# Row norm, gates and the mixture of experts of a Trainium2 kernel, written as one stage instead of two

## The chip, the cores and the metric

The kernel runs on one core of a Trainium2 chip. The metric is the device time of one execution in microseconds (us), from the first to the last instruction of the program. The kernel before was run three times: 1919.68, 1930.69 and 1932.3 us, so its median is 1930.69 us. Each engine of the core (PE is TensorE, DVE is VectorE, ACT is ScalarE, POOL is GpSimd, SP is SyncE, which issues DMAs here) runs its own instruction list in order; they wait for each other by semaphores only.

## The reference, cut to what matters

The input `x` has 8 x 512 rows of 128 numbers. Both parts work on the normalised rows `xn`, and the result is `x + attention(xn) + ffn(xn)`. The change concerns the norm and the second part only:

```python
xn = _layernorm(x, axis=-1)                       # 4096 rows of 128
h = xn @ Wm + bm
t = h.reshape(bs * L_ * H, HD)                    # 8 slots of 16 numbers per row
logits = t @ expert_emb                           # 16 experts
w = jax.nn.softmax(logits, axis=-1)
topw, topi = jax.lax.top_k(w, K)                  # K = 2
hmid = jax.nn.gelu(einsum('td,edi->tei', t, W1) + b1, approximate=False)
eo = einsum('tei,eio->teo', hmid, W2) + b2
comb = (take_along_axis(eo, topi[:, :, None], axis=1) * topw[:, :, None]).sum(axis=1)
ffn = comb.reshape(bs, L_, d) @ Wo + bo
```

The attention part (16 heads, a small network on each score, softmax, two products) is the longer half of the program, and not a line of it is changed.

## The kernel before, in words

The program is three stages in a row, each with its own block of engine programs. No engine begins a stage before all have ended the one ahead.

**Norm and gates** (`norm_and_gates`). All 4096 rows are loaded into `x_all` in four DMAs. DVE takes statistics of all 32 blocks of 128 rows (lines 249 and 250), ACT the square root. Then a loop goes over 8 chunks of 512 rows: DVE normalises a chunk (line 270), PE transposes it (359), ACT copies it out of PSUM to `xT` (329) and SP stores it to DRAM (`xnT_scratch`, which attention reads too). PE multiplies by `Wm` (363), ACT adds the bias (332), PE makes the logits (367). DVE finds the two largest of 16 experts in 13 chained instructions (284 to 304), ACT takes the exponential (337), POOL makes probabilities of it (229), DVE multiplies them by the selection (308), PE transposes these gates (375), ACT copies them (340) and SP stores them (`gT_scratch`). In this stage one engine mostly waits for another.

**Experts** (`experts`). Again 8 chunks of 512 rows, in a loop of two chunks a turn, with the first and the last chunk written out. For a chunk, PE makes `t` in four slot pairs (`slots`, line 635, one chunk ahead) and DVE splits them into `tr` (575 and 578). A chunk has 8 groups g = 0 to 7. Each group has four "ups" of two products (651), each followed by one Gelu of 128x1024 on ACT (559), and two "downs" of four products (661) on the Gelus of the group before. Each down gives one unit, which DVE scales by a gate into `z` (612); a chunk has 16 units. The gates come from DRAM in copies spread over partitions (`gs`, line 492, two 256 KB DMAs a group, up to four groups ahead). The 16 units of a chunk are summed by 32 short products (`merge_experts`, 674) in groups 1 and 2 of the next chunk, DVE copies the sum (593), PE projects it (681) in group 3, and DVE adds the row of `x` and the bias (599). What sets the order on PE in a group is the code of `chunk`: up, up, down, down of the group before, up, up, and then what stands beside (merge in groups 1 and 2, projection in 3, slots in 4 to 7). `p_hid` has two buffers, so an up waits for the Gelu two before it; `p_eo` has two, so a down waits for the unit two before it.

**Attention** starts when the experts have ended.

## Time and profile before

| what | us |
|---|---|
| median of three runs (lowest, highest) | 1930.69 (1919.68, 1932.3) |
| the profiled execution, its own time | 1939.73 |
| its span, first to last instruction | 1937.9 |
| norm and gates, with the end of the stage | 0 to 139.9 |
| experts, start to the first up | 139.9 to 166.3 |
| experts, from the first up | 166.3 to 519.9 |
| attention | 519.9 to 1937.9 |

The profiled execution took 9.0 us longer than the median of the runs. The page of the profile gives the busy time of each engine over the span, a strip of 40 slices with the granted TensorE clock, DMA queues, the chain of work that ended last, and the costliest groups. The trace behind it answers for a window, an engine or a line; rows of it are shown below with all that the forecast uses.

### The profile page before, as it was taken

How to read it: one execution, taken by the hardware profiler on the slowest of the kernel's cores; microseconds unless marked ns; L12 is line 12 of the kernel's file. 1: busy time of each engine (PE TensorE's matmuls, PEld its weight loads, DVE VectorE, ACT ScalarE, POOL GpSimd, SP SyncE). 2: the span in 40 equal slices, each digit the busy share in tenths (PEclk: the TensorE clock that was granted, in tenths of full speed). 3: DMA queues.
4: the chain of work that ended last, by engine and by line, in shares of the span. 5: the costliest groups of instructions: out<-in, count | busy, mean ns of one | idle time of the engine just before them, and what ended most of it. 6: DMA issues, size and time to landing. Idle time of an engine off the chain costs nothing.

```text
span 1937.9 us, 57352 instructions
## 1 busy us (share of the span) xinstructions
PE 1650.8 (85%) x23504; PEld 921.5 (48%) x23504; DVE 1144.8 (59%) x2646; ACT 1058.5 (55%) x1967; POOL 520.3 (27%) x410
## 2 busy tenths in 40 slices
PE   2435998898658999999899889999999999998997
PEld 1211222223245456556645655664565566456545
DVE  5862445444236666666666666666666666666654
ACT  1214778788215565456556555655654555565564
POOL 0100000000123342343334234333433432352330
PEclk8556999999768999999999999999999999999999
DMA  2013333333245545554654555365455546545551
GB/s 68 32 41 99 117 119 110 131 116 126 90 134 160 183 125 155 172 174 116 175 178 130 147 180 172 114 180 180 128 157 170 168 115 182 177 130 140 185 154 28
DMA packets 244846, 264.55 MB, mean 137 GB/s; under 512 B 116352, under 2 KB 191744, under 8 KB 244480
## 3 DMA queue, kind: packets, MB, share of 16 engines
q1 hardware_dynamic: 244608, 261.14, 44.7%
q8 instruction: 178, 2.92, 0.6%
q14 instruction: 60, 0.49, 0.1%
HBM read 134.98 MB, written 92.54 MB: 117 GB/s over the span
## 4 chain that ended last, share of the span: by engine, by line
PE 51%; ACT 9%; DVE 6%; issue 4%; DMA 2%; POOL 1%; SPq 1%; DVEq 0%; ACTq 0%; POOLq 0%
PE p_up L1432 13%; PE p_gap L1345 9%; PE p_gap L1368 6%; PE p_gap L1386 6%; PE p_gap L1329 5%; PE p_down L1411 5%; ACT hid L1156 4%; ACT pr L1145 4%; PE p_gap L1443 3%; DVE std L1178 3%; PE p_gap L1398 2%; ACT L1156 2%; DVE pT L1235 1%; DMA rsb<-r_scratch 1%; DVE pr L1260 1%
## 5 line engine op out<-in xcount | busy, mean ns | idle before, releaser
L1156 ACT ACTIVATE hid<-p_up,cols 128x160 f32<-128x160 f32 (+31 forms) x512 | 331.1, 697 | 464.5 <-PE p_up L1432 463.7
L1121 POOL TENSOR_TENSOR pr<-xa,ker_mask 128x32 f32<-128x32 f32 (+31 forms) x256 | 333.8, 1316 | 439.2 <-DMA xa<-s_scratch 326.6
L1145 ACT ACTIVATE pr<-pr,nmx 128x80 f32<-128x80 f32 (+31 forms) x512 | 256.3, 502 | 97.0 <-DVE nmx L1260 96.9
L559 ACT ACTIVATE e_hid<-e_phid,b1c 128x1024 f32<-128x1024 f32 x256 | 265.9, 1114 | 70.8 <-PE e_phid L651 70.8
L1178 DVE TENSOR_SCALAR std<-p_gap 128x512 f32<-128x512 f32 (+1 forms) x352 | 210.5, 637 | 155.1 <-PE p_gap L1345 154.3
L1235 DVE COPY pT<-p_gap 128x512 f32<-128x512 f32 x320 | 214.4, 687 | 97.1 <-PE p_gap L1368 93.8
L1345 PE MATMUL p_gap<-kk,raw 64*128 64x384 f32 (+3 forms) x1024 | 233.0, 486 | 45.0 <-DVE std L1178 22.4
L1368 PE MATMUL p_gap<-a_ident,pr 128*128 128x128 f32 x1280 | 196.2, 284 | 25.6 <-DVE std L1178 13.9
L1260 DVE CUSTOM_DVE_ANT_0 pr<-p_down,pr 128x80 f32<-128x80 f32 (+31 forms) x512 | 199.3, 426 | 28.8 <-PE p_down L1411 25.5
L1432 PE MATMUL p_up<-ker_rows,w_up 32*64 32x16 f32 (+31 forms) x4096 | 182.2, 412 | 30.8 <-ACT hid L1156 30.6
L1368 PEld LDWEIGHTS p_gap<-a_ident,pr 128*128 128x128 f32 x1280 | 141.9, 143 | 119.9 <-issue 63.8
L1096 POOL TENSOR_TENSOR raw<-raw,rot 128x512 f32<-128x512 f32 x64 | 81.6, 1275 | 421.5 <-DMA rot<-raw_sin 421.4
L612 DVE SCALAR_TENSOR_TENSOR z<-p_eo,b2c,gs 128x512 f32<-128x512 f32 x128 | 96.1, 751 | 159.2 <-PE p_eo L661 80.8
L1386 PEld LDWEIGHTS p_gap<-pT,vv 128*64 128x64 f32 x5120 | 157.4, 139 | 40.9 <-DVE std L1178 27.5
L1411 PE MATMUL p_down<-hid,w_down 64*32 64x16 f32 (+31 forms) x4096 | 175.1, 399 | 1.4 <-DVE nmx L1260 1.4
L1386 PE MATMUL p_gap<-pT,vv 128*64 128x64 f32 x5120 | 166.4, 225 | 9.5 <-DVE std L1178 6.1
L1432 PE MATMUL p_up<-xa,w_up 32*64 32x16 f32 (+31 forms) x4096 | 170.2, 388 | 0.0
L1345 PEld LDWEIGHTS p_gap<-kk,raw 64*128 64x128 f32 x1024 | 103.8, 195 | 135.7 <-issue 55.6
L1329 PE MATMUL p_gap<-a_xT,wqkv 128*128 128x128 f32 x1024 | 147.5, 291 | 12.8 <-DMA a_xT<-xnT_scratch 10.3
L1329 PEld LDWEIGHTS p_gap<-a_xT,wqkv 128*128 128x128 f32 x1024 | 127.5, 197 | 40.4 <-issue 13.1
L651 PE MATMUL e_phid<-tr,w1r 64*128 64x512 f32 x512 | 110.2, 476 | 42.4 <-ACT e_hid L559 38.8
L661 PE MATMUL p_eo<-e_hid,w2p 128*32 128x512 f32 x1024 | 139.8, 669 | 2.0 <-ACT e_hid L559 2.0
(98 smaller groups left out, 1605.3 us busy)
## 6 DMA issues: line engine op xcount, KB each, us to landing
s_scratch<-std SPq DMA_DIRECT2D x112, 512.0 KB, 3.8
gs<-gT_scratch SPq DMA_DIRECT2D x128, 256.0 KB
rot<-raw_sin SPq DMA_DIRECT2D x256, 128.0 KB, 2.5
s_scratch<-std SPq DMA_DIRECT2D x64, 384.0 KB, 3.5
rsb<-r_scratch SPq DMA_DIRECT2D x128, 128.0 KB, 3.3
xa<-s_scratch SPq DMA_DIRECT2D x8, 512.0 KB, 5.5
xa<-s_scratch SPq DMA_DIRECT2D x8, 496.0 KB, 4.4
xa<-s_scratch SPq DMA_DIRECT2D x8, 480.0 KB, 4.5
```

What stands on the lines that cost most here:

```text
L559: nc.scalar.activation(hid[:, j % AB], p_hid[:, j % HB], ACT.Gelu, bias=b1c[:, ep:ep + 1])\
L1121: nc.gpsimd.tensor_tensor(pr[:, 2 * s:2 * s + 2, w], xa[:, s % RING, :, wx], ker_mask[:, :, wx], ALU.add)\
L1145: nc.scalar.activation(pr[:, t, keys(ib, t)], pr[:, t, keys(ib, t)], ACT.Exp, scale=-1.0, bias=nmx[:, t:t + 1], accum_out=sums[:, t:t + 1] ...
L1156: nc.scalar.activation(hid[:, t // 2 % 2, two, 0:n_keys], p_up[:, two, 0:n_keys], ACT.Gelu, bias=cols[:, 3:4]).then_inc(gelu_done, 1)
L1178: nc.vector.tensor_scalar(std[:, slot, 0:2 * heads * n].rearrange("p (i r n) -> p r i n", r=2, n=n)[:, r], two[r].ps[:, 0:heads * n].rearr ...
L1235: nc.vector.tensor_copy(pT[:, kb, :, 4 * TQ * four:4 * TQ * (four + 1)], bank.ps.rearrange("p (i h) -> p h i", h=H)).then_inc(bank.read, 1)
L1329: last_mm = nc.tensor.matmul(bank.ps[:, i * P:(i + 1) * P], wqkv[:, m * P:(m + 1) * P], xT[:, ib, :], start=True, stop=True)
L1345: mm = nc.tensor.matmul(two[r].ps[:, i * n:(i + 1) * n], raw[rows, c, :], kk[rows, c, 0:n], start=True, stop=True)
L1368: last_mm = nc.tensor.transpose(bank.ps[:, i * P:(i + 1) * P], pr[:, GT * G + 4 * four + i, c0:c0 + P], ident[:])
L1386: last_mm = nc.tensor.matmul(bank.ps[HD * r:HD * r + HD, i * GQ:(i + 1) * GQ], vv[:, kb, h * HD:(h + 1) * HD], pT[:, kb, h, :], start=(kb ...
L1411: last_mm = nc.tensor.matmul(p_down[to:to + 2 * H, t, 0:n_keys], w_down[r:r + HH].rearrange("p c h -> p (c h)"), hid[r:r + HH, s % 2, i, 0 ...
L1432: mm = nc.tensor.matmul(p_up[q:q + HH, i, 0:n_keys], w_up[r:r + PE_ROWS, kind].rearrange("p c n -> p (c n)"), rows[r:r + PE_ROWS, t, windo ...
```

## The change

Norm, gates and experts become one stage, `norm_and_experts`, whose code is fully written out (no loops at run time). The work for the gates of chunk n+1 and for the norm of chunk n+2 stands between the expert units of chunk n. `xT` stays in SBUF in two buffers; the loads of `xnT_scratch`, of the tiled `Wm` and of the rows of `x` in the experts are gone (POOL makes the tiled copy, and adds the bias to `x_all` in place). Constants have semaphores of their own, and eight copies of `W1` and the Gelu bias are issued by ACT. The reads of PSUM that ACT did for the gates are DVE's now. Line numbers in this section are those of the changed kernel.

The core of the diff, the order that the changed code gives to each engine:

```diff
+        LOADS = ((0, KC), (KC, EARLY), (EARLY, 16), (16, 24), (24, BLOCKS))
...
-        @block.sync   # norm_and_gates: store xT and gates; experts: load xT, gates, rows
+            store_xT(0)
+            for n in range(CHUNKS):
+                store_gates(n)
+                for g in range(GROUPS_E):
+                    load_gates(n, g)
+                    if g == 1 and n + 1 < CHUNKS:
+                        store_xT(n + 1)
+                    if g == 6 and n:
+                        store_rows(n - 1)
...
+        @block.scalar
+            deviations(0, 0, EARLY)
+            exponentials(0)
+            for n in range(CHUNKS):
+                for g in range(GROUPS_E):
+                    for q in range(EU):
+                        nc.scalar.activation(hid[:, j % AB], p_hid[:, j % HB], ACT.Gelu, bias=b1c[:, ep:ep + 1])\
+                            .then_inc(gelu_done, 1)
+                    if g == (0 if n else 1) and n + 1 < CHUNKS:
+                        exponentials(n + 1)
+                    if g == 1 and n == 0:
+                        deviations(1, EARLY, BLOCKS)
...
+        @block.vector
+            statistics(0, (0, 1))
+            deviations(0, 0, EARLY)
+            normalise(0)
+            xT_read(0, p_eo[:, 0, :])
+            normalise(1)
+            hT_read(0, p_eo[:, 1, :])
+            split_weights()
+            split_slots(0, 0)
+            largest(0, p_eo[:, 0, :])
+            for part in range(3):
+                gates(0, part)
+            xT_read(1, p_c[:])
+            split_slots(0, 1)
+            for part in range(3, GATE_PARTS):
+                gates(0, part)
+            gT_read(0, p_eo[:, 1, :])
+            split_slots(0, 2)
+            hT_read(1, p_c[:])
+            split_slots(0, 3)
+            largest(1, p_c[:])
+            statistics(1, (2, 3, 4))
...
+            def beside(n, u):                      # after unit u of chunk n
+                if n and u == 3:
+                    read_merged(n - 1)
+                if n and u == 5:
+                    add_rows(n - 1)
+                if n + 1 < CHUNKS:
+                    for part in (GATES_AT if n else GATES_FIRST).get(u, ()):
+                        gates(n + 1, part)
+                    if u >= 7 and u % 2 == 1 and u <= 13:
+                        split_slots(n + 1, (u - 7) // 2)
+                    if u == 7:
+                        gT_read(n + 1, p_c[:])
...
+                if n + 2 < CHUNKS:
+                    if u == 8:
+                        normalise(n + 2)
+                    if u == 9:
+                        xT_read(n + 2, p_c[:])
+                    if u == 11:
+                        hT_read(n + 2, p_c[:])
+                    if u == 13:
+                        largest(n + 2, p_c[:])
+            GATES_AT = {0: (0, 1), 1: (2,), 2: (3, 4), 3: (5,), 4: (6, 7), 5: (8,), 6: (9, 10, 11)}
...
+        @block.tensor
+            def beside(n, g):                      # after the ups of group g of chunk n
+                if n == 0:
+                    if g == 0:
+                        slots(0, 1)
+                        project_heads(1, p_c[:])
+                        slots(0, 2)
+                    if g == 1:
+                        slots(0, 3)
+                        logits(1, p_c[:])
+                elif g in (1, 2):
+                    merge_experts(n - 1, 2 * g - 2)
+                    merge_experts(n - 1, 2 * g - 1)
+                elif g == 3:
+                    project(n - 1)
+                if n + 1 < CHUNKS:
+                    if g >= 4:
+                        slots(n + 1, g - 4)
+                    if g == 4:
+                        transpose_gates(n + 1, p_c[:])   # waits for gate_ready, and xf_ready (n > 0)
+                if n + 2 < CHUNKS:
+                    if g == 5:
+                        transpose_rows(n + 2, p_c[:])    # waits for gT_ready
+                    if g == 6:
+                        project_heads(n + 2, p_c[:])
+                    if g == 7:
+                        logits(n + 2, p_c[:])
```

The parts 0 to 11 of `gates` are the instructions of lines 288 to 308 of the kernel before: part 3 is two (sum and reciprocal), each other is one. `largest` is lines 284 and 285.

**ACT, after the Gelus of group 0 of a chunk** (`e_hid` is the Gelu, `ex` the exponential). Before, a chunk of the experts is Gelus only:

```order
L559 ACTIVATE e_hid<-e_phid,b1c 128x1024 [waits e_consts]
L559 ACTIVATE e_hid<-e_phid,b1c 128x1024 [waits up_done] x3
L559 ACTIVATE e_hid<-e_phid,b1c 128x1024 [waits up_done,down_done]
```

Now, in chunk 1:

```order
L378 ACTIVATE e_hid<-p_hid,b1c 128x1024 [waits up_done] x3
L364 ACT_TABLE_LOAD [waits diff_ready]
L364 ACTIVATE ex<-logit 128x512 [waits n_prob_ready]
L378 ACT_TABLE_LOAD [waits up_done]
L378 ACTIVATE e_hid<-p_hid,b1c 128x1024 [waits down_done]
```

One exponential and two table loads stand between two Gelus, once in each of chunks 1 to 6; chunk 0 has them after group 1, with a square root behind them.

**DVE, around the units 6 to 9 of a chunk** (`z` is a unit, `tr` the split of the slots). Before (the written-out chunk 0; the other chunks are alike):

```order
L612 SCALAR_TENSOR_TENSOR z<-p_eo,b2c,gs 128x512 [waits down_done,gs_loaded3]
L612 SCALAR_TENSOR_TENSOR z<-p_eo,b2c,gs 128x512 [waits down_done]
L575 TENSOR_SCALAR tr<-p_m,bm_rep,e_parts 128x512 [waits t_psum]
L578 SCALAR_TENSOR_TENSOR tr<-p_m,bm_rep,tr 128x512 [waits tr_hi]
L612 SCALAR_TENSOR_TENSOR z<-p_eo,b2c,gs 128x512 [waits down_done,gs_loaded0]
```

Now, in chunk 1 (`t`, `first`, `n_gate` are steps of the gates, `xn` the normalised rows):

```order
L602 SCALAR_TENSOR_TENSOR z<-p_eo,b2c,gs 128x512 [waits merged,down_done,gs_loaded3]
L496 TENSOR_TENSOR t<-t,red 128x512 [waits n_step]
L499 TENSOR_TENSOR first<-first,t 128x512 [waits n_step]
L503 TENSOR_TENSOR n_gate<-n_prob,first 128x512 [waits n_prob_ready,n_step]
L602 SCALAR_TENSOR_TENSOR z<-p_eo,b2c,gs 128x512 [waits merged,down_done]
L513 TENSOR_SCALAR tr<-p_m,bm_rep,e_parts 128x512 [waits t_psum,up_done]
L516 SCALAR_TENSOR_TENSOR tr<-p_m,bm_rep,tr 128x512 [waits tr_hi]
L450 COPY n_gT<-p_c 128x512 [waits gT_psum,gT_stored]
L602 SCALAR_TENSOR_TENSOR z<-p_eo,b2c,gs 128x512 [waits merged,down_done,gs_loaded0]
L432 TENSOR_SCALAR xn<-x_all,n_small 128x128 [waits xT_psum]
L432 TENSOR_SCALAR xn<-x_all,n_small 128x128 x3
```

Three gate steps stand between the two units of group 3, and a copy and four normalising instructions behind them.

**PE, end of group 4 of a chunk** (`p_hid` is an up, `p_m` the slots, `p_c` with `n_gate` the transposed gates). Before:

```order
L635 MATMUL p_m<-e_xT,wm_rep 128x512 [waits e_xT_loaded,tr_ready]
L651 MATMUL e_phid<-tr,w1r 128x512 [waits e_gelu_done,tr_ready]
L651 MATMUL e_phid<-tr,w1r 128x512
L651 MATMUL e_phid<-tr,w1r 128x512 [waits e_gelu_done]
```

Now, in chunk 1:

```order
L641 MATMUL p_m<-n_xT,wm_rep 128x512 [waits xT_ready,tr_ready]
L633 MATMUL p_c<-n_ident,n_gate 128x128 [waits gate_ready,xf_ready]
L633 MATMUL p_c<-n_ident,n_gate 128x128 x3
L662 MATMUL p_hid<-tr,w1r 128x512 [waits e_gelu_done]
L662 MATMUL p_hid<-tr,w1r 128x512
L662 MATMUL p_hid<-tr,w1r 128x512 [waits e_gelu_done]
```

Behind the slots of groups 4, 5, 6 and 7 now stand the transposes of the gates, the transposes of the rows, the product with `Wm` and the logits, each waiting for DVE, and ahead of the next group's ups.

## Rows read from the trace of the kernel before

**Rows 1.** The page, DMA issues: KB each, median us from issue to landing.

```profile
s_scratch<-std SPq DMA_DIRECT2D x64, 384.0 KB, 3.5
```

**Rows 2.** Windows: busy us (x instructions) by engine, PEclk, DMA share, GB/s.

```profile
0.00:139.90 139.90, 48.21 (x144) 28.69 (x144) 98.45 (x192) 29.69 (x41) 10.87 (x13) 0.64 0.14 46
...
166.30:519.90 353.60, 307.77 (x1912) 96.76 (x1912) 150.16 (x200) 267.15 (x257) 10.24 (x8) 0.93 0.32 109
519.90:1937.90 1418.00, 1286.52 (x21440) 794.09 (x21440) 888.07 (x2244) 761.70 (x1669) 498.86 (x388) 0.97 0.52 153
```

**Rows 3.** Timeline: start, us, engine, line, what [idle before <-releaser].

```profile
5.40 0.29 DVE L249 BATCH_NORM_STATS2 stats<-x_all  x1 [5.40 <-DMA x_all<-in_L_attn_x]
...
19.25 0.28 DVE L250 BATCH_NORM_STATS2 stats<-x_all 128x6 f32<-128x128 f32 x1
...
21.84 1.11 DVE L270 TENSOR_SCALAR xn<-x_all,n_small 128x128 f32<-128x128 f32 x4
...
23.10 1.08 PE L359 MATMUL n_pT<-n_ident,xn 128*128 128x128 f32 x4 [23.10 <-DVE xn L270]
...
25.05 2.05 PE L363 MATMUL n_pH<-n_xT,n_wm 128*128 128x512 f32 x2 [0.86 <-ACT n_xT L329]
...
33.42 0.62 ACT L337 ACTIVATE ex<-logit 128x512 f32<-128x512 f32 x1
```

**Rows 4.** Groups by line, DVE, 20 to 140: busy, mean ns | idle.

```profile
L304 DVE TENSOR_TENSOR first<-first,t 128x512 f32<-128x512 f32 x8 | 5.5, 692 | 0.3
```

**Rows 5.** Timeline, the experts before their steady run.

```profile
149.25 2.07 PE L635 MATMUL p_m<-e_xT,wm_rep 128*128 128x512 f32 x2 [12.55 <-DMA bm_rep<-in_L_ffn_bm]
151.45 0.81 DVE L575 TENSOR_SCALAR tr<-p_m,bm_rep,e_parts 128x512 fp32r<-128x512 f32 x1 [15.98 <-PE p_m L635]
...
165.04 1.22 DVE L588 TENSOR_TENSOR w1r<-w1f,w1r 128x1024 fp32r<-128x1024 f32 x1
...
175.56 0.75 DVE L612 SCALAR_TENSOR_TENSOR z<-p_eo,b2c,gs 128x512 f32<-128x512 f32 x1 [9.30 <-PE p_eo L661]
...
182.88 4.13 ACT L559 ACTIVATE e_hid<-e_phid,b1c 128x1024 f32<-128x1024 f32 x4 [0.87 <-PE e_phid L651]
```

**Rows 6.** Timeline, one group of the experts, with slots beside.

```profile
247.28 0.73 PE L651 MATMUL e_phid<-tr,w1r 64*128 64x512 f32 x4
247.82 4.13 ACT L559 ACTIVATE e_hid<-e_phid,b1c 128x1024 f32<-128x1024 f32 x4 [0.86 <-PE e_phid L651]
...
247.94 1.12 PE L635 MATMUL p_m<-e_xT,wm_rep 128*128 128x512 f32 x2
...
249.99 0.50 PE L651 MATMUL e_phid<-tr,w1r 64*128 64x512 f32 x2 [0.49 <-ACT e_hid L559]
...
250.42 1.92 PE L661 MATMUL p_eo<-e_hid,w2p 128*32 128x512 f32 x16
```

**Rows 7.** Timeline, PE, downs of one group and merges of the next.

```profile
260.44 3.52 PE L661 MATMUL p_eo<-e_hid,w2p 128*32 128x512 f32 x16
...
264.56 1.92 PE L674 MATMUL p_c<-z,merge 128*32 128x512 f32 x16
```

**Rows 8.** Windows in the experts, columns as in rows 2.

```profile
261.00:264.00 3.00, 3.00 (x18) 0.50 (x10) 0.00 (x0) 0.93 (x1) 0.00 (x0) 0.55 0.52 197
```

**Rows 9.** Timeline of DVE, the first units of three chunks.

```profile
224.02 1.61 DVE L612 SCALAR_TENSOR_TENSOR z<-p_eo,b2c,gs 128x512 f32<-128x512 f32 x2 [7.51 <-PE p_c L674]
...
265.69 1.61 DVE L612 SCALAR_TENSOR_TENSOR z<-p_eo,b2c,gs 128x512 f32<-128x512 f32 x2 [7.54 <-PE p_c L674]
...
305.79 1.61 DVE L612 SCALAR_TENSOR_TENSOR z<-p_eo,b2c,gs 128x512 f32<-128x512 f32 x2 [5.90 <-PE p_c L674]
```

**Rows 10.** Timeline, ACT, a change of table.

```profile
535.67 0.20 ACT L1134 ACTIVATE cols<-cols 128x2 f32<-128x2 f32 x1
535.89 1.28 ACT L1136 ACT_TABLE_LOAD   x1
...
537.18 0.20 ACT L1136 ACTIVATE cols<-cols 128x2 f32<-128x2 f32 x1
```

More of the change, by code:

```diff
@@ L548, in _, with exponentials @@
+            def exponentials(n):
+                if n:
+                    act.wait_ge(prob_ready, n)
+                act.wait_ge(diff_ready, n + 1)
+                nc.scalar.activation(ex[:], logit[:], ACT.Exp).then_inc(ex_ready, 1)
             act.sem_inc(gelu_done, HB)
-            act.wait_ge(consts, 16 * N_CONST)
-            def chunk(n, par, first, last):
+            deviations(0, 0, EARLY)
+            exponentials(0)
+            act.wait_ge(w2_loaded, 32)
+            for n in range(CHUNKS):
@@ new lines, in _ @@
+            for n in range(CHUNKS):
+                for g in range(GROUPS_E):
+                    up(n, EU * g)
+                    up(n, EU * g + 1)
+                    if n == 0 and g == 1:
+                        transpose_gates(0, p_eo[:, 1, :])
+                    if n or g:
+                        prev = (n, g - 1) if g else (n - 1, GROUPS_E - 1)
+                        down(*prev, 0)
+                        down(*prev, 1)
+                    up(n, EU * g + 2)
+                    up(n, EU * g + 3)
+                    beside(n, g)
```

669 lines of the change are left out of this document (314 added, 355 removed).

## The prediction

> **What bounds the kernel now.** I read the windows by stage first. The norm and gates last 139.9 us with PE busy 48 of them, the experts from their first up 353.6 us with PE busy 308 and ACT 267, attention 1418 us [rows 2]. Attention's code is the same, so it is carried over. The first stage is bound by a chain that hops between engines; what the reader is to see is how little each engine does in it. In the second stage I read one group in order of time [rows 6]. The ups at 247.28 are followed by a Gelu at 247.82 (0.54), two Gelus take 2.06 (four take 4.13), the last up starts 0.11 later at 249.99, downs start 0.43 after it and the next ups stand 1.85 behind their start: 0.54 + 2.06 + 0.11 + 0.43 + 1.85 = 4.99 us. So ACT idles 0.87 us a group and PE about as long, and a group is a loop of both. With the merges beside, PE alone fills the group (ups 2 x 0.73, downs 1.85, merges 1.85 = 5.2 at most).
>
> **Term 1, the start: minus 119.5 us.** I compare one instant: the third Gelu of group 2 of chunk 0, the first of the series at 182.88 [rows 5]. Its new time follows from the order.
> - The first rows land at 5.4 (0.29 us a block of statistics, [rows 3]); I take 9.0 for the last of eight blocks, since the second load lies behind three constants. From the last statistics to the first normalising took 2.6 [rows 3]: 11.3 now, as eight columns are shorter than 32. Normalising (1.11), transposes (1.08) and a copy of 0.7 (DVE moves 128x512 in 0.69, [rows 4]) lead to 14.4. The next chunk's normalising stands on DVE to 15.6; the product with Wm (2.05) ends at 16.6, its read at 17.4.
> - The split of W1 (two passes, 2.0 together at most, the longer 1.22, [rows 5]) ends at 19.4, the first slots (2.07) end on PE at 18.7 and their split (0.81 and 0.75, [rows 5]) at 21.0. Logits (as many columns as the product, 2.05) end at 20.7, `largest` (two of 0.69) at 22.4. The exponential (0.62) and a table load put the first Gelu at 24.3.
> - DVE then does gate steps 0 to 2 (24.6), a copy (25.3), waits for the slots behind four ups (29.3), splits (30.9), does nine steps and a reciprocal (37.7). PE transposes the gates to 38.9. DVE copies (39.6), splits (41.2), reads (41.9); slots and logits at the low clock go on to 48.0; `largest` ends at 49.5, 24 statistics at 0.3 and six small steps at 58.1. That is past the store of the gates and their reload. ACT meanwhile stops for the second square root and resumes about 59.7. Unit 0 ends at 58.9, gate steps come between, the down of unit 3 starts after unit 1 (61.0) and ends at 62.8; the Gelu in question starts 0.6 later, at 63.4.
> 182.9 minus 63.4 is 119.5. The square root of the later blocks inside chunk 0 is thus in this term. The slots' constants are not late: 14 issues took SyncE from 139.9 to 149.25 before [rows 5], 0.67 each, and the 15th is out by 11 now; ACT issues twelve DMAs, by that pace 8 us, before its square root is due at 10.4. Bounds 110 (the constants land 10 us later, behind the loads of `x`) and 126 (less of the low clock).
>
> **Term 2, table changes on ACT: plus 15.6.** An exponential of 0.62 [rows 3] stands between two loads of 1.28, each followed by its function 0.01 later [rows 10]: 3.18. Of it 0.87 falls into ACT's idle time, leaving 2.31; because the fourth up of the next group needs a Gelu behind it and the merges stand after that up, I take 2.6. Six chunks (1 to 6): 15.6. The two earlier ones are in term 1.
>
> The Trainium skill (ScalarE: Activation LUTs, What ACT_TABLE_LOAD costs) counts a drain of about 1.38 us with every switch. The trace shows none: the function before the load ends at 535.87 and the load starts at 535.89 [rows 10]. By the page a pair of switches would cost 2.76 us more, 16.6 in six chunks, and the sum would end at 1865.
>
> **Term 3, gates among units 0 to 5: plus 6.** DVE is in order. Behind unit 0 stand two steps at 0.72, so unit 1 ends 0.65 after the down that needs its bank; behind unit 2 a sum, a reciprocal and a step (1.65) make unit 3 0.9 late. 1.55 where PE is full. If the clock falls there, or ACT's stop lets DVE run ahead, nothing of it shows: 0 to 9.3, I take 1.0 a chunk.
>
> **Term 4, groups 4 to 7: plus 9.5.** Group 4: unit 6 starts 1.13 after the downs' start, the three gate steps behind it end 2.95 later, so the gates' transposes (0.55 at full clock, half of 1.08 in [rows 3]) hold the next up about 0.5. Group 5: 0.05. In groups 6 and 7 PE has the product with Wm or the logits (1.12 each at full clock, as the slots in [rows 6]) besides the slots: ups 0.66, slots 1.06, product 1.06, two ups 0.86, downs 1.85 = 5.5 against 5.0. 1.5 for each of chunks 0 to 5, 0.5 for chunk 6. DVE has some 34 us of work a chunk (16 units, 12.4; 14 gate instructions, 9.9; four splits, 6.3; five copies and adds, 3.4; normalising, 1.2), below 40: full, not the bound.
>
> **Term 5, the clock: plus 6.** The downs at 260.44 took 3.52 us at a granted clock of 0.55 (a mean between 1.0, 2.4 GHz, and 0.5, 1.2 GHz), those 10 us earlier 1.92, as the merges behind them [rows 6, 7, 8]: 1.6 lost. Before that fall PE had a group with nothing beside. The fall comes in every second chunk: unit 0 follows the one before by 41.67, then 40.10 [rows 9]. In the new program ACT's 3.18 us come just there, and PE waits twice behind a Gelu. I take 1.8 a chunk instead of the 0.8 of now: +1.0 x 6. Bounds 0 (fuller groups 4 to 7 keep the clock up) and 20 (two falls a chunk).
>
> **Costed at nothing.** The store and reload of gates in front of `gs` loads: these run three groups (15 us) ahead; a store lands in some 3.5 us [rows 1], and that is covered, and without the cover each us would be paid seven times. SyncE loses seven loads of `xT` and eight of rows, so its queue is shorter. POOL gets two operations a chunk of 1.4 us at most (10.87 us for eight probabilities and small ones, [rows 2]), whose results DVE needs groups later. The stage's end and attention's start are unchanged.
>
> **Sum.** -119.5 + 15.6 + 6 + 9.5 + 6 = -82.4. The profiled execution took 1939.7 (span 1937.9, [rows 1]); that gives 1857. It was 9.0 above the median of the runs, 1930.7, and I forecast the median: 1848.3, said as 1849.
>
> **Rivals.**
> - *The insertions cost double.* Terms 3 and 5 at their upper ends (9.3, 20) and term 1 at 110: +27, 1876. For it: any step of DVE now holds the bank of a down, and PE's waits feed back to ACT. Against it: DVE idles over half of the experts today. Chance 0.17.
> - *They hide.* Terms 3 and 5 at zero, term 2 at 1.9, term 4 halved: -21, 1828. For it: PE's idle and ACT's idle lie in different halves of the group. Chance 0.12.
> - *Table changes cost the drain.* Were the gap of 0.02 in the trace not general: 1865. Chance 0.06.
> - *The change doesn't overlap.* The chain of a chunk's gates waits in line at each engine and its 14 us (139.9 less 27 for the ends, by eight) stay nearly whole: 7.9 more in each of six chunks, 1896. Against it: in the order, every step has a group of 5 us for 0.7. Chance 0.05.
> - *Slower: PE stays at the low clock in the merged stage.* Waits between many small pieces keep the granted clock at 0.5, as in the gates today (0.64 over the stage, [rows 2]). Downs and merges then cost 1.6 more for each of ten sets a chunk, six products of 512 columns 0.95 each, three sets of 128-column products 0.5, 32 ups 0.3 (of the 0.43 that each takes): 33 us a chunk, 231 in seven, 2080. It decides from two and a half such chunks on. Against it: PE's busy share rises by 3 us in 40. Chance 0.03.
>
> **Chances and range.** Forecast 0.57 (own range 1836 to 1862), the others as given. What a measurement can tell from no change is 1%, 19 us. Faster by more takes all but the slow rival and a worse version of the non-overlapping one: 0.93; within 1% 0.04; slower 0.03. The range takes in both neighbours and the bounds of term 1: 1824 to 1882.
>
> **What would show it.** First Gelu near 24 and unit 0 near 58: term 1. A load, a 0.62 activation and a load once a chunk, PE idle some 2 us behind: term 2. Unit 0 to unit 0 of consecutive chunks near 46 to 47, and 40 before: terms 2 to 5 together; the granted clock by group parts off term 5. The forecast is wrong if unit 0 comes after 75, if that distance is over 51 or under 43, or if attention's stretch is not 1418.

## The result, and the profile after it

The changed kernel takes **1833.3 us** (median of 4 runs, 1827.6 to 1835.8) against 1929.2 for the kernel before on the same chip: a ratio of 0.951, 95% interval 0.947 to 0.955, so 4.9% faster. The forecast was 1849 in 1824 to 1882. The time lies in the range, but not in the forecast's own range (1836 to 1862): the gain of term 1 was priced too low, and terms 2 and 4 too high. The profiled execution took 1835.83 with a span of 1834.0, which is 103.9 less than the span of 1937.9 before; the sum had forecast 82.4 less.

The windows by stage answer [rows 2]. Norm and gates no longer have a stretch of their own; the second window ends where attention begins.

```profile
0.00:53.70 53.70, 22.17 (x76) 10.12 (x76) 34.73 (x88) 17.00 (x18) 4.51 (x9) 0.83 0.40 104
53.70:421.70 368.00, 316.16 (x1988) 107.81 (x1988) 223.47 (x347) 280.51 (x267) 17.88 (x15) 0.94 0.30 102
421.70:1834.00 1412.30, 1278.59 (x21440) 790.42 (x21440) 887.84 (x2244) 762.37 (x1669) 498.64 (x388) 0.97 0.52 154
```

Attention starts at 421.7 instead of 519.9. DVE has 73 us more to do among the experts than before, PE 8 us, ACT 13 us.

The timeline of the start (start, us, engine, line, what [idle before <-releaser]) answers [rows 3, 5]:

```profile
23.57 4.13 ACT L378 ACTIVATE e_hid<-p_hid,b1c 128x1024 f32<-128x1024 f32 x4
...
28.57 0.81 DVE L513 TENSOR_SCALAR tr<-p_m,bm_rep,e_parts 128x512 fp32r<-128x512 f32 x1 [4.14 <-PE p_m L641]
...
47.20 4.73 DVE L405 BATCH_NORM_STATS2 stats<-x_all 128x6 f32<-128x128 f32 x24
...
52.84 0.75 DVE L602 SCALAR_TENSOR_TENSOR z<-p_eo,b2c,gs 128x512 f32<-128x512 f32 x1
...
53.74 3.82 PE L678 MATMUL p_eo<-e_hid,w2p 128*32 128x512 f32 x16 [7.87 <-DVE z L602]
...
54.48 2.12 ACT L378 ACTIVATE e_hid<-p_hid,b1c 128x1024 f32<-128x1024 f32 x2
...
58.32 4.18 ACT L378 ACTIVATE e_hid<-p_hid,b1c 128x1024 f32<-128x1024 f32 x4 [1.73 <-PE p_hid L662]
```

The Gelu that term 1 uses as its mark came at 58.32 (forecast 63.4, before 182.88). Ahead of it stands the longest hole of the new start: PE waits 7.87 us for unit 0, and DVE cannot do unit 0 because the statistics of the other 24 blocks stand before it.

One chunk in its steady run shows what the table changes do. First ScalarE, then TensorE:

```profile
182.28 2.12 ACT L378 ACTIVATE e_hid<-p_hid,b1c 128x1024 f32<-128x1024 f32 x2 [0.34 <-PE p_hid L662]
184.42 1.28 ACT L364 ACT_TABLE_LOAD   x1
185.72 0.63 ACT L364 ACTIVATE ex<-logit 128x512 f32<-128x512 f32 x1
186.37 1.28 ACT L378 ACT_TABLE_LOAD   x1
187.66 4.13 ACT L378 ACTIVATE e_hid<-p_hid,b1c 128x1024 f32<-128x1024 f32 x4
```

```profile
184.89 1.92 PE L678 MATMUL p_eo<-e_hid,w2p 128*32 128x512 f32 x16
188.83 0.50 PE L662 MATMUL p_hid<-tr,w1r 64*128 64x512 f32 x2 [2.01 <-ACT e_hid L378]
189.83 0.79 PE L662 MATMUL p_hid<-tr,w1r 64*128 64x512 f32 x2 [0.50 <-ACT e_hid L378]
190.56 3.06 PE L692 MATMUL p_c<-z,merge 128*32 128x512 f32 x16
...
195.44 1.06 PE L678 MATMUL p_eo<-e_hid,w2p 128*32 128x512 f32 x8 [0.16 <-DVE z L602]
...
201.31 1.06 PE L678 MATMUL p_eo<-e_hid,w2p 128*32 128x512 f32 x8 [0.63 <-DVE z L602]
...
205.46 1.92 PE L678 MATMUL p_eo<-e_hid,w2p 128*32 128x512 f32 x16
...
209.60 0.63 PE L633 MATMUL p_c<-n_ident,n_gate 128*128 128x128 f32 x4 [0.49 <-DVE n_gate L503]
```

There are three kinds of wait in it: PE for ACT behind the table changes (2.01), PE for a unit that stands behind gate steps on DVE (0.16 and 0.63), PE for the last gate step (0.49). And the merges at 190.56 took 3.06 us instead of the 1.92 of [rows 7]; the window over them shows a mean granted clock of 0.61 (columns as in [rows 2]):

```profile
190.50:193.60 3.10, 3.10 (x20) 0.64 (x18) 0.95 (x2) 1.29 (x2) 0.00 (x0) 0.61 0.00 0
```

DVE does unit 0 of successive chunks at these times, which answers [rows 9]:

```profile
145.72 0.75 DVE L602 SCALAR_TENSOR_TENSOR z<-p_eo,b2c,gs 128x512 f32<-128x512 f32 x1 [8.89 <-PE p_c L692]
...
192.65 0.75 DVE L602 SCALAR_TENSOR_TENSOR z<-p_eo,b2c,gs 128x512 f32<-128x512 f32 x1 [9.90 <-PE p_c L692]
...
237.77 0.75 DVE L602 SCALAR_TENSOR_TENSOR z<-p_eo,b2c,gs 128x512 f32<-128x512 f32 x1 [8.82 <-PE p_c L692]
```

The distances are 46.93 and 45.12, against 41.67 and 40.10 before. To see what such a chunk consists of, I cut both traces at unit 0. First the kernel before, then the changed one (length, PE, PEld, DVE, ACT, POOL busy, PEclk, DMA share, GB/s):

```profile
224.02:265.69 41.67, 37.75 (x244) 11.94 (x240) 19.53 (x26) 33.11 (x33) 1.28 (x1) 0.96 0.35 121
265.69:305.79 40.10, 36.16 (x244) 11.84 (x240) 19.55 (x27) 33.26 (x33) 1.28 (x1) 1.00 0.36 123
```

```profile
145.72:192.65 46.93, 41.38 (x262) 14.50 (x258) 30.54 (x48) 37.06 (x36) 2.55 (x2) 0.94 0.34 107
192.65:237.77 45.12, 39.42 (x262) 13.97 (x258) 30.54 (x49) 36.70 (x35) 2.55 (x2) 0.99 0.33 111
```

Length less PE's busy time is PE's idle time: 3.9 us a chunk before, 5.7 (45.12 - 39.42) and 5.55 now. Busy time grew by two things, 18 more product instructions (262 for 244, as the profile counts them) and more time at the lower clock; the experiments part them.

**Where the 103.9 us came from.** The mark came 124.6 earlier (182.88 to 58.32). From the mark to the start of attention the changed kernel needs 26.2 more (421.67 - 58.32 = 363.35 against 520.05 - 182.88 = 337.17). Attention, whose code is the same, took 1412.3 instead of 1417.9, 5.5 less. 124.6 - 26.2 + 5.5 = 103.9.

### The profile page after: what moved, and what is told of

Its sections match the earlier page's. It is cut to its first block, busy times and chain, and to the rows that moved or that the text cites. A ratio compares the mean times of both kernels' runs of the same rounds, so it can differ in the third digit from the quotient of the medians.

```text
span 1834.0 us, 55968 instructions
## 1 busy us (share of the span) xinstructions
PE 1616.9 (88%) x23504; PEld 908.3 (50%) x23504; DVE 1146.0 (62%) x2678; ACT 1059.9 (58%) x1953; POOL 521.0 (28%) x411
## 4 chain that ended last, share of the span: by engine, by line
PE 49%; ACT 11%; DVE 6%; issue 5%; DMA 2%; POOL 2%; SPq 1%; DVEq 0%; ACTq 0%; POOLq 0%
PE p_up L1475 14%; PE p_gap L1388 8%; PE p_gap L1411 6%; PE p_gap L1429 6%; PE p_gap L1372 5%; PE p_down L1454 5%; ACT pr L1188 4%; ACT hid L1199 4%; PE p_gap L1486 3%; DVE std L1221 3%; ACT L1199 2%; PE p_gap L1441 2%; DMA rsb<-r_scratch 2%; DVE pT L1278 1%; DVE pr L1303 1%
## 5 line engine op out<-in xcount | busy, mean ns | idle before, releaser
L378 ACT ACTIVATE e_hid<-p_hid,b1c 128x1024 f32<-128x1024 f32 x256 | 268.9, 1113 | 85.5 <-PE p_hid L662 84.8
L678 PE MATMUL p_eo<-e_hid,w2p 128*32 128x512 f32 x1024 | 133.2, 633 | 14.1 <-DVE z L602 12.0
L662 PE MATMUL p_hid<-tr,w1r 64*128 64x512 f32 x512 | 108.2, 479 | 41.2 <-ACT e_hid L378 40.3
```

The source lines that it names most:

```text
L378: nc.scalar.activation(hid[:, j % AB], p_hid[:, j % HB], ACT.Gelu, bias=b1c[:, ep:ep + 1])\
```

## The experiments

Where a kernel leaves out or changes part of the computation, its paragraph says so. Besides the total I use one length: from unit 0 of chunk 1 to unit 0 of chunk 7, six chunks, called the **six-chunk length** below. It holds neither the start nor attention, nor what follows unit 0 of chunk 7. It was 245.4 us before and 272.1 in the changed kernel.

**Writing out the loops, alone.** The kernel before, its three stages kept, with the hardware loops of norm, gates and experts as Python loops:

```diff
-                with dve.Fori(0, KQ - 1) as k:
+                for k in range(KQ - 1):
...
-            with pe.Fori(0, CHUNKS - 1) as i:
+            for i in range(CHUNKS - 1):
```

> The kernel before with its loops written out in norm, gates and experts, and nothing else changed (three stages, same order). Theory A, the gain is the overlap of the stages: only the statistics get faster (a block from 0.51 us to 0.2, with the later loads then the bound: some 5 to 8 us), the gate chunks stay near 14 us and unit 0 to unit 0 stays near 40.9 us; total about 1920, at most 15 us under the kernel before. Rival B, a good part of the 96 us is the loops themselves (register work and branches ahead of each wait): 1880 or less, with gate chunks at 11 us or less.

Measured: 1913.7 us, ratio 0.991 (0.988 to 0.994). That is 19.5 us under the kernel before, some 5 more than theory A allows and far from rival B's 1880. So of the 4.9% about one comes with the mere writing out, and the rest with the merged stage. Overlap is not the only thing that the merging brings (loads are gone, and ScalarE issues some of the others), and no run parts these. The first gain is in the statistics. VectorE at the start of this kernel:

```profile
5.15 1.45 DVE L249 BATCH_NORM_STATS2 stats<-x_all 128x6 f32<-128x128 f32 x7 [5.15 <-DMA x_all<-in_L_attn_x]
6.52 0.28 DVE L250 BATCH_NORM_STATS2 stats<-x_all 128x6 f32<-128x128 f32 x1
6.95 1.45 DVE L249 BATCH_NORM_STATS2 stats<-x_all 128x6 f32<-128x128 f32 x7 [0.16 <-DMA x_all<-in_L_attn_x]
```

Eight blocks take 1.65 us, 0.2 each. Before, 32 blocks took from 5.40 to 19.53 [rows 3], 0.44 each, of which 0.29 is the instruction: in the loop one block followed the other after 0.50, and the rest passed between the iterations. The statistics were done at 12.2 instead of 19.5, unit 0 came at 166.1 instead of 175.6. The six-chunk length stayed at 245.6, so the loop over chunks cost nothing in the steady run. Attention started 19.0 us sooner (501.1 for 520.1). Of that 9.5 is there at unit 0, 3.4 more came in chunk 0, and 6.4 behind unit 0 of chunk 7, where PE's mean granted clock was 0.94 for 0.83. How much of those last two belongs to the loops isn't shown.

**No table changes in the chunks.** The exponential is replaced by a function of the same table (the gates are then not the reference's):

```diff
-                nc.scalar.activation(ex[:], logit[:], ACT.Exp).then_inc(ex_ready, 1)
+                nc.scalar.activation(ex[:], logit[:], ACT.Gelu, bias=1.0, scale=1e-4).then_inc(ex_ready, 1)
```

> The changed kernel with the exponential of the gates replaced by a Gelu of nearly constant value (so the gates are not the reference's): no table load is left between the Gelus of chunks 1 to 6; the 0.63 us activation stays. Theory A, the stop on ACT is 1.28 + 0.63 + 1.28 less 0.87 of idle time, and it brings a low-clock spell for the merges behind it (1.1 us): unit 0 to unit 0 falls from 45.9 to about 42.5, total about 1833 - 6 x 3.4 - 2 = 1811. Rival B, DVE's order gives back the time: the distance stays above 44.5, total 1825 or more. Rival C, a switch also costs a drain of 1.4 us: total under 1800.

Measured: 1815.8 us, ratio 0.939 (0.935 to 0.943), 5 us above theory A's 1811; rivals B and C fall. The six-chunk length fell from 272.1 to 259.2, 2.15 a chunk. That is less than the 2.56 that the two loads take: part of the stop lay beside ACT's idle time, and in four of the six chunks the downs ahead of the merges now run at the low clock (3.54 us at 178.02). The Trainium skill (ScalarE: Activation LUTs, What ACT_TABLE_LOAD costs) puts a switch at some 2.66 us, the load and a drain of 1.38. The rows above show 1.28, and the next activation 0.01 to 0.02 after it, and taking both switches away gave back 2.15 a chunk. Here the measurement decides: no drain.

**Two filling products where PE was idle.** Two products of 512 columns into a bank that is free, in front of the last up before the merges, in every chunk from 1:

```diff
+                    if n and g == 1:
+                        for _ in range(2):
+                            nc.tensor.matmul(p_m[:], wm_rep[:, 0].rearrange("p t a q -> p (t a q)"), xT[:, n % 2, :],
+                                             start=True, stop=True)
```

> The changed kernel with two products more (512 columns into the free bank of the slots, never read) on PE in group 1 of chunks 1 to 7, where it waits for the Gelu behind the table loads. Theory A, the idle time of PE there (2.9 us) is what lets the clock fall: the merges of group 1 take 1.92 us and not 3.06, unit 0 to unit 0 is about 1.1 us shorter in chunks 1 to 6, total 5 to 8 us under the changed kernel. Rival B, the fall has its cause in group 0 ahead of it, where PE has nothing beside: merges still 3.0, and the total is the same or up to 5 us longer, since the products stand in the way.

Measured: 1831.1 us, ratio 0.947 (0.943 to 0.951), not told apart from the changed kernel. But the trace is clear: the merges took 1.92 or 1.93 in every chunk, as theory A has it, and five of the six chunks stood at 1.00, the fourth at 0.96 (one window from unit 0 to unit 0):

```profile
146.28:191.30 45.02, 40.96 (x266) 14.56 (x262) 30.52 (x49) 36.88 (x36) 2.54 (x2) 1.00 0.32 112
```

So the fall of the clock in the merges hangs on what PE does in that hole. The two fillers kept PE busy for 1.98 us there, and the next up came no later: 3.94 us behind the start of the downs, with them and without. The six-chunk length fell by only 2.4 (to 269.6).

**The exponential one group later.**

```diff
-                    if g == (0 if n else 1) and n + 1 < CHUNKS:
+                    if g == 1 and n + 1 < CHUNKS:
```

> The changed kernel with the exponential and its two table loads one group later in chunks 1 to 6: after the Gelus of group 1 and not of group 0. Theory A, ACT's stop then lies beside PE's merges, PE idles 1.9 us less in one piece and the clock falls in fewer chunks: unit 0 to unit 0 is 1 to 2 us shorter, total 5 to 12 us under the changed kernel. Rival B, the stop costs 2.3 us wherever it stands and group 2 has more of it, since PE is full there: total within 3 us of the changed kernel.

Measured: 1823.1 us, ratio 0.946 (0.941 to 0.951), and the six-chunk length is 267.0, five less: theory A. The same 3.2 us on ACT now meet a PE that has the merges still to do. TensorE in this kernel, around the table changes at 187.28 to 190.50:

```profile
185.26 1.93 PE L692 MATMUL p_c<-z,merge 128*32 128x512 f32 x16
...
191.68 0.50 PE L662 MATMUL p_hid<-tr,w1r 64*128 64x512 f32 x2 [1.34 <-ACT e_hid L378]
192.69 0.50 PE L662 MATMUL p_hid<-tr,w1r 64*128 64x512 f32 x2 [0.50 <-ACT e_hid L378]
193.11 1.92 PE L692 MATMUL p_c<-z,merge 128*32 128x512 f32 x16
```

PE waits 1.34 instead of 2.01 for ACT, and both merges run at 1.92. The second is the gain: over the six chunks PE's idle time is the same (32.8 us, 32.6 in the changed kernel), and its busy time is 234.2 instead of 239.4.

**VectorE's gate steps at fewer places.**

```diff
-            GATES_AT = {0: (0, 1), 1: (2,), 2: (3, 4), 3: (5,), 4: (6, 7), 5: (8,), 6: (9, 10, 11)}
+            GATES_AT = {1: (0, 1, 2), 3: (3, 4, 5), 5: (6, 7, 8, 9), 6: (10, 11)}
```

> The same work; VectorE's gate steps go to other places among the units (0 to 2 at place 1, 3 to 5 at 3, 6 to 9 at 5, 10 and 11 at 6, where the change has them at every place from 0 to 6). Theory A (the steps of VectorE cost little where they stand: two waits of the down product for a unit, 0.16 and 0.63 us a chunk in the changed kernel): distances of unit 0 stay within 0.5 us of 45.9, the time within 3 us of 1833. Theory B (steps stand in the way of units that are awaited): fewer places, less delay: distances of 44.9 to 45.3, time 1825 to 1829. Theory C (three or four steps in a row make one unit late enough for TensorE to wait): distances of 46.5 to 47, time 1837 to 1840.

Measured: 1822.75 us, ratio 0.944 (0.941 to 0.947). It was more than theory B had said (theory A and C fall): the six-chunk length fell to 264.8, 7.3 less. Only the two last steps of the gates still stand between the two units of a group, in group 3, and no down waits for a unit; what PE waits for is the last step, 1.30 instead of 0.49. But these two changes cancel: over the six chunks PE waits 7.8 us for DVE, 7.1 in the changed kernel. So theory B's reason isn't the cause. What did go is the slow merges: they take 1.92 in every chunk, where the changed kernel has 2.85 to 3.08 in chunks 1 to 6, some 6 us together. The clock still falls once a chunk, now in the downs ahead of the merges. The window of one chunk, and its end on PE:

```profile
188.71:233.09 44.38, 40.10 (x262) 14.41 (x258) 30.91 (x49) 36.87 (x36) 2.54 (x2) 0.96 0.33 114
```

```profile
226.48 3.35 PE L678 MATMUL p_eo<-e_hid,w2p 128*32 128x512 f32 x16
230.42 0.50 PE L662 MATMUL p_hid<-tr,w1r 64*128 64x512 f32 x2 [0.59 <-ACT e_hid L378]
```

These downs lie beside the table changes of ACT. From their start to the next up 3.94 us pass (226.48 to 230.42), and just as much in the changed kernel, where they took 1.92 and PE then waited 2.01 (184.89 to 188.83). A spell at the low clock costs nothing where PE would wait for ACT anyway; in the merges it costs its 1 us.

**The statistics of chunk 1 earlier.** They stand ahead of the splitting of chunk 0's slots, in the 4.14 us in which DVE was idle, and ACT takes the second square root one group sooner:

```diff
+            statistics(1, (2, 3, 4))
...
-            statistics(1, (2, 3, 4))
```

> At the start alone: the statistics of chunk 1 stand on VectorE ahead of the splitting of chunk 0's slots, in the idle time of 4.14 us there (24.4 to 28.6 in the changed kernel), and ScalarE takes the second square root after group 0 of chunk 0 instead of after group 1. Theory A (unit 0 of chunk 0 at 52.84 waits for VectorE's order, behind 3 to 5 us of statistics): unit 0 at 48 to 50, TensorE's idle time at 53.7 (8 us) shorter by 3 to 5, total 3 to 5 less, 1828 to 1830. Theory B (rows of the input, not VectorE's order, set the start: the idle time is a wait for loads): unit 0 where it was, or the splitting later by what the statistics take: 1833 to 1837.

Measured: 1827.9 us, ratio 0.948 (0.945 to 0.952). By ratio and interval it isn't told apart from the changed kernel, but the mark it was made for moved:

```profile
49.08 0.75 DVE L602 SCALAR_TENSOR_TENSOR z<-p_eo,b2c,gs 128x512 f32<-128x512 f32 x1 [1.11 <-DMA gs<-gT_scratch]
```

Unit 0 comes 3.8 us sooner, as theory A has it (the six-chunk length stays at 272.1), and what ends its wait is a new releaser: the gates that went out to memory and came back. They are next in line behind the statistics.

**Five of the twelve gate steps left out.** Steps 5 to 9 (the second maximum and what follows) are missing for chunks 2 to 7, so the gates are not the reference's:

```diff
-            GATES_AT = {0: (0, 1), 1: (2,), 2: (3, 4), 3: (5,), 4: (6, 7), 5: (8,), 6: (9, 10, 11)}
+            GATES_AT = {0: (0, 1), 1: (2,), 3: (3, 4), 6: (10, 11)}
```

> Leaves out gate steps 5 to 9 of VectorE (the second maximum and what follows from it) for chunks 2 to 7, so that its gates are not the reference's. It measures what VectorE's gate steps among the units cost. Forecast on record: 1.0 us a chunk for all steps, so some 0.4 for these five. Theory A (they cost what the down product is seen to wait, at most 0.8 a chunk): unit 0 distances 0.3 to 0.8 below 45.9, time 1829 to 1832. Theory B (VectorE is well ahead, they are hidden): unchanged to 0.2, 1832 to 1834. Theory C (VectorE sets the chunk: five steps of small size with their fixed costs come off whole, 1 to 1.5 a chunk): distances near 44.6, time 1823 to 1826.

Measured: 1824.1 us, ratio 0.946 (0.942 to 0.949). The six-chunk length fell to 265.0, 1.2 a chunk for five steps. Size and total are theory C's, but not its reason: VectorE still stands idle 8.7 to 9.9 us ahead of unit 0 in chunks 1 to 6, so it doesn't set the chunk. PE's waits for it went from 7.1 us to 2.3 over the six chunks, and the merges were slow in three chunks instead of six.

**Both left out**, the table changes and the five steps:

> No table change in the chunks (the exponential is replaced by a Gelu) and gate steps 5 to 9 left out, so that the gates are not the reference's. Alone the first left distances of 43.1 in the mean, 2.2 above the kernel before, and the second took 1.0 off. Theory A (the terms add): mean distance 42.1 to 42.3, attention starts near 396, total near 1809. Theory B (the gate steps cost only because TensorE, held up by the table change, came back to a busy VectorE): distances stay at 43.0, total near 1815.

Measured: 1799.85 us, ratio 0.933 (0.928 to 0.937), well under both theories. The six-chunk length is 245.6, that of the kernel before (245.4). The four kernels make a square:

| six-chunk length, us | table changes | none |
|---|---|---|
| all gate steps | 272.1 | 259.2 |
| five left out | 265.0 | 245.6 |

The two terms don't add: alone they give 12.9 and 7.1, together 26.4. One chunk of the last kernel against one at the same clock without table changes (second fence):

```profile
94.98:135.96 40.98, 38.57 (x262) 14.18 (x258) 27.64 (x44) 34.24 (x34) 2.55 (x2) 1.00 0.36 123
```

```profile
97.43:139.60 42.17, 38.65 (x262) 13.83 (x258) 30.52 (x48) 34.16 (x34) 2.55 (x2) 1.00 0.34 119
139.60:183.39 43.79, 40.34 (x262) 14.07 (x258) 30.52 (x49) 34.21 (x34) 2.55 (x2) 0.96 0.35 115
```

Three things are to be read. At full clock a chunk with all new products keeps PE busy for 38.6 us, against 36.16 before: the moved products are 2.5. The five steps cost 1.2 at full clock (42.17 - 40.98), and all of it is PE's idle time (3.52 against 2.41). And with them the clock falls to 0.96 in four of the six chunks, and a full chunk then costs 1.6 more; without them none did.

That last point is why the two don't add. Without table changes PE has no stop of ACT to wait for, so the slow downs ahead of the merges (3.54 us at 178.02, for instance) are paid in full. With table changes in place they lie beside that stop, as above, and cost nothing. So in the right column of the table the five steps take with them 6.8 us of waits for DVE and 7.2 of PE's busy time; in the left column they take 4.8 of waits for DVE and, of the slow spells, only the three in the merges that are gone.

**Everything that helped, together** (the later exponential, the early statistics and the four places for the gate steps):

> Three edits in one: the exponential after group 1 instead of after group 0, chunk 1's statistics ahead of the splitting of chunk 0's slots, and the gate steps at four places instead of seven. Theory A (they act apart and add up): 10 of the first, 3 to 5 of the second, 0 +- 3 of the third: 1815 to 1823, unit 0 distances near 44.3, unit 0 of chunk 0 at 48 to 50. Theory B (with the exponential after group 1 its results come later, and three gate steps at one place then wait for them and hold up the units): distances of 45 to 46, 1824 to 1832.

Measured: 1824.1 us, ratio 0.946 (0.942 to 0.949). They did not add, as theory B says, though the distances are theory A's: 265.7 for the six chunks, no better than one of them alone. The window of a chunk says why:

```profile
184.30:228.63 44.33, 38.61 (x262) 14.17 (x258) 30.91 (x49) 36.77 (x36) 2.54 (x2) 1.00 0.35 114
```

PE's busy time is down to 38.61 at full clock, but 5.7 us of idle time is left, 1.32 of it in the wait for the last gate step and 1.97 behind the table changes. The later exponential and the four places had each brought the merges to 1.92 by themselves (in all chunks but one, and in all), and that gain can be had only once.

**The same with the gate steps ending sooner**:

```diff
+            GATES_AT = {1: (0, 1, 2, 3, 4, 5, 6), 3: (7, 8, 9), 5: (10, 11)}
```

> As the combined kernel (exponential after group 1, chunk 1's statistics early), with VectorE's gate steps placed to end sooner: 0 to 6 at place 1, where VectorE stood idle for 4.22 us in the combined kernel, 7 to 9 at place 3, 10 and 11 at place 5. In the combined kernel TensorE waited 1.32 us a chunk for the last gate step. Theory A (that wait is on the path of each chunk): distances of unit 0 fall from 44.33 to 43.0 to 43.4, attention starts at 395 to 399, total 1814 to 1819 against 1824.08. Theory B (another engine sets the chunk as soon as TensorE waits less, ScalarE with its 16 Gelus and one switch): distances stay above 44, total 1822 to 1826.

Measured: 1832.0 us, ratio 0.947 (0.943 to 0.950); the six-chunk length is 270.7, five more than in the combined kernel. Theory B has the distances (44.3 to 47.5), but neither theory has the time or the reason. The wait for the last step is gone, PE waits for ACT alone, and what that was worth went to the clock:

```profile
139.90:184.21 44.31, 40.00 (x262) 14.53 (x258) 31.29 (x49) 36.76 (x36) 2.99 (x2) 0.96 0.33 113
184.21:231.67 47.46, 43.09 (x262) 15.00 (x258) 31.38 (x48) 37.07 (x36) 2.99 (x2) 0.89 0.32 106
```

PE idles 4.3 us instead of 5.7, and is busy 40.0 and 43.1 instead of 38.6, for the same 262 product instructions. The excess lies mostly in the merges right behind the table changes: 2.79 to 3.64 us in each of the six chunks, where the combined kernel has 1.92 behind the same wait of 1.97. Why the clock falls in one order of waits and not in another stays open. It doesn't follow the idle time alone: PE idled least without table changes and the five steps (2.41 a chunk, clock 1.00) and most in the combined kernel (5.7, clock 1.00), and it falls in most of the kernels between.

**Both kernels once more**, for the spread of attention:

> The kernel before once more, for the spread of the attention stretch, whose code none of the kernels changes: 1417.9 in the profile of before and 1412.3 in that of the changed kernel. Theory A (spread between executions): 1411 to 1419 here, not tied to the kernel. Theory B (the changed kernel's attention is shorter for a reason): 1417.5 to 1418.5 again.

> The changed kernel once more. Theory A (the attention stretch spreads between executions): 1411 to 1419, unit 0 of chunk 1 at 100.6 and distances as before to 0.1 us. Theory B: attention at 1412 to 1413 again.

Measured: 1932.9 and 1826.0 in one execution each. Attention took 1409.1 in the kernel before (it had been 1417.9) and 1407.9 in the changed one (1412.3). Over all fourteen traces it lies between 1407.9 and 1417.9, whatever the kernel. That is theory A, with a wider spread than its 1411 to 1419. But what theory A said of the repeat of the changed kernel missed: unit 0 of chunk 1 came at 98.06 and not at 100.6, and two distances differ from the first trace by 1.4 and 1.5 us (45.63 and 46.62 for 47.01 and 45.09). The six-chunk length repeats better: 272.1 both times in the changed kernel, where such differences cancelled, 245.4 and 247.0 in the one before. That is why I judge the terms by it and not by the total.

The length leaves out the end of the stage, from unit 0 of chunk 7 to attention. It took 49.0 and 46.2 us in the two traces of the changed kernel, at a mean granted clock of 0.86 and 0.92, and 42.9 to 43.0 at 1.00 in the kernels with the later exponential, the four places, the five steps left out and the three edits together. So part of what these save in the total lies there.

The kernels side by side, over the six chunks (PE's waits in us; "slow merges" counts the chunks 1 to 6 whose merges behind ACT's stop, or in its place, took over 2.5 us):

| kernel | length | PE waits for ACT | PE waits for DVE | slow merges |
|---|---|---|---|---|
| before | 245.4 | 23.5 | 0 | 0 |
| changed | 272.1 | 25.2 | 7.1 | 6 |
| no table changes | 259.2 | 12.3 | 9.4 | 0 |
| fillers | 269.6 | 14.6 | 9.3 | 0 |
| later exponential | 267.0 | 23.7 | 9.0 | 1 |
| four places | 264.8 | 18.0 | 7.8 | 0 |
| five steps out | 265.0 | 18.6 | 2.3 | 3 |
| both out | 245.6 | 12.3 | 2.6 | 0 |
| three edits | 265.7 | 27.5 | 7.9 | 0 |
| gate steps end sooner | 270.7 | 26.7 | 0 | 6 |

## Why the prediction came out as it did, point by point

- **Term 1, the start (minus 119.5; measured 124.6).** The mechanism and the order of the steps were right: first Gelu at 23.57 for 24.3. The term was 5 us short in its last part. `largest` ended at 47.3, where the low clock in slots and logits had been expected to bring 49.5; 24 statistics were taken at 0.3 each and took 4.73, 0.197 each; six small steps took 0.9 for 1.4. Their price was that of one instruction by itself, 0.29 in a row of a loop. In written-out code one starts before the other has ended, as the first experiment shows on the kernel before. In the repeat of the changed kernel the same Gelu came at 57.02, so 1.3 of the 5 us is within the spread.
- **Term 2, table changes (plus 15.6; measured 12.9).** Taking them away gave 12.9 in the six chunks with all gate steps in place, and 19.3 (265.0 - 245.6) where five steps were gone. The forecast had one price for a stop of ACT; the runs have two, by what else PE loses there. The load of 1.28 and no drain, as the trace of attention had shown [rows 10], held in the new place; the rival in which the drain is paid (1865) falls.
- **Term 3, gates among the units (plus 6).** The places were right: a down waits 0.16 and 0.63 for a unit. As waits, the price was too high if anything: 4.1 us over the six chunks (the other 3.0 of the waits for DVE are the 0.5 a chunk that term 4 has for the last gate step). As a cost to the chunk it was too low: five of the twelve steps alone are worth 7.1, and 13.6 (259.2 - 245.6) where no table change is in the way, since the steps also decide where the clock falls. Putting all twelve at other places gave 7.3 with no less waiting for DVE.
- **Term 4, groups 4 to 7 (plus 9.5).** This is the step that failed most: 1.5 a chunk was forecast, and from the downs of group 4 (205.46) to those of the next chunk's first group (226.07) PE took 20.61 against four times the 4.99 of [rows 6], 0.65 more. The gates' transposes waited 0.49, as said. But groups 6 and 7 took 5.10 and 5.15, not 5.5. One of them in TensorE's timeline:

```profile
217.68 0.74 PE L662 MATMUL p_hid<-tr,w1r 64*128 64x512 f32 x4
218.35 1.12 PE L641 MATMUL p_m<-n_xT,wm_rep 128*128 128x512 f32 x2
219.31 1.02 PE L621 MATMUL p_c<-n_xT,n_wm 128*128 128x512 f32 x2
220.26 0.73 PE L662 MATMUL p_hid<-tr,w1r 64*128 64x512 f32 x4
220.92 1.92 PE L678 MATMUL p_eo<-e_hid,w2p 128*32 128x512 f32 x16
```

  From start to start the slots take 0.96 and the product 0.95, where 1.06 each had been taken, and the ups before the downs 0.66 instead of 0.86: they run back to back, since the Gelus they hang on are done by the time a full PE comes. A PE that is full doesn't wait for ACT, and I had counted some of both. The last kernel of the square says the same from the other side: it does in 245.6 us what the kernel before does in 245.4, with 18 more product instructions in each of five chunks and 4 in the sixth. PE's waits for ACT fell from 23.5 to 12.3 us, and its clock stayed at 1.00, where it had fallen to 0.96 in every second chunk.
- **Term 5, the clock (plus 1.0 a chunk).** At full clock the products take 38.65; in the changed kernel they took 39.42 and 41.38, a mean of 1.75 more. Before it was 0.8 (36.16 and 37.75). The growth is 0.95, as said, and the fillers bear out the cause for the merges. That a slow spell costs nothing beside ACT's stop, and that taking a wait away can bring one on, as in the last variants, was not foreseen.
- **Costed at nothing.** The stage's end moved by 1.6 and attention by 5.5, both within what the repeated kernels show. The forecast itself had named a stretch of attention other than 1418 as a sign of being wrong; that sign was badly chosen, since the kernel before has 1409.1 in its repeat. Its other sign, a distance under 43, was met only by chunk 6 (42.75), which has 14 product instructions fewer than the chunks before it. SyncE and the return of the gates stood nowhere ahead of PE in the changed kernel; once the statistics were moved, the return did, by 1.11 us.
- **The sum.** It forecast 37.1 to be given back behind the mark, and 26.2 were. Of the 10.9 between them, term 4 is some 5 (0.85 in six chunks), term 2 is 2.7 and the end of the stage 1.6; the rest, some 1.5, is between terms 3 and 5. This split takes term 2 at 12.9; since the terms depend on one another it isn't the only one. With the 5.1 of term 1 and 5.5 of attention's spread that makes the 21.5 between -82.4 and -103.9. The forecast of the median, 1848.3, was off by 15.0 only: the profiled execution of the kernel before lay 9.0 above its median and that of the changed kernel 2.5, and this 6.5 is about what attention's spread put in. The rival "they hide" gave 1828, nearer to the 1833.3 than the forecast was, but not for its reason: it had the gate steps and the clock at nothing, and both cost what was forecast or more, while what hid was PE's own added work.
- **A better version.** Three edits, each small, came out lower by ratio than the changed kernel's 0.951 (0.947 to 0.955): the four places 0.944 (0.941 to 0.947), the later exponential 0.946, all together 0.946. They were not timed side by side with the changed kernel, and the three can't be told from one another. I would take the first, one line long.

## What to carry to other kernels

When stages are merged, price the inserted pieces together, not in a list: here the sum of separate terms was off by 11 us in 37, and two pieces taken out one by one gave 20 us where both together gave 26. Ask of each delay what the engine would do in that time otherwise: a spell at the low clock was free beside ScalarE's stop and cost its full length in the merges. When an edit helps, look in the trace for what it changed: moving the gate steps gained 7.3 us, but not by less waiting for VectorE, which was its reason. And judge such edits by a stretch of the trace that repeats to 2 us, since another stage's spread of 10 us hides them in the total.

## What the runs showed of the hardware that I had not expected

**VectorE and GpSimd hold each other up.** In the changed kernel GpSimd's addition took 1.71 us once, and VectorE's step beside it 1.64:

```profile
32.45 0.70 DVE L487 TENSOR_TENSOR t<-logit,red 128x512 f32<-128x512 f32 x1
32.57 1.71 POOL L336 TENSOR_TENSOR x_all<-x_all,bo_row 128x512 f32<-128x512 f32 x1
33.19 1.64 DVE L490 TENSOR_TENSOR t<-t,erev 128x512 f32<-128x512 f32 x1
```

Elsewhere the two take 1.27 and 0.69. The numbers fit a turn-taking: the addition came 0.12 after a step of VectorE and took 0.44 more, about that step's rest; the next step came 1.09 before the addition's end and took 0.95 more. The Trainium skill (SBUF — State Buffer, SBUF: two separate sides) calls the ports they share an exclusive lock where VectorE has two inputs in SBUF and GpSimd's instruction reads SBUF. The trace agrees to within 0.14 us (0.58 of the first step was left, 1.09 of the addition). In the variant whose gate steps end sooner the addition meets the first of these steps in every chunk from 2 on:

```profile
190.24 1.72 POOL L336 TENSOR_TENSOR x_all<-x_all,bo_row 128x512 f32<-128x512 f32 x1
```

GpSimd's busy time there is 2.99 a chunk, against 2.55. In the changed kernel's steady run they don't meet, which the gate steps' place decides.

**Less waiting can cost more.** Between the last two variants with their same 262 product instructions a chunk, the one whose PE idled 1.4 us less was busy 1.4 to 4.5 us more, at a granted clock of 0.96 and 0.89 instead of 1.00. What sets it off is open.

**The granted clock and the time of a product can disagree.** In norm and gates of the kernel before, the window from 0 to 139.9 has a mean granted clock of 0.64, and in its repeat the same window has 1.00. The product with `Wm` took 2.08 us at 58.80 in the one and 2.08 at 59.98 in the other, and PE was busy for 48.21 and 50.09 us. So in a stage where PE mostly waits, the column doesn't tell how fast the products went; their own rows do. In the experts the two go together in the rows shown: merges of 3.06 at 0.61, chunks of 41.38 and 39.42 busy at 0.94 and 0.99.
